# A six-stage decoder on eight cores: the thresholds of the ternary weights move from VectorE to GpSimd

**Trace summary.** The page is one execution under the profiler, slowest core; times in us unless marked ns, Lnnn a source line. Parts: engine busy times, 40 slices in busy tenths (PEclk is TensorE's granted clock), DMA queues, the critical chain, the costliest instruction groups (busy, mean ns, idle before and its releaser), DMA issues.

```text
span 360.3 us, 9296 instructions; the slowest of 8 cores (353.5 to 360.3 us)
## 1 busy us (share of the span) xinstructions
PE 324.7 (90%) x3849; PEld 246.5 (68%) x3853; DVE 234.2 (65%) x634; ACT 200.1 (56%) x445; POOL 115.5 (32%) x108
## 2 busy tenths in 40 slices
PE   2975898999999999998789779999999999999994
PEld 1525577789888864443235365988798887699994
DVE  4695888776647684838899940747223589953575
ACT  2493575577537414574996952645837644684230
POOL 2000246626787110099626000141402334041110
PEclk9996599999999999999899957999999999999998
DMA  6735788100000000000010000000000000000001
GB/s 160 211 120 121 223 189 162 30 2 3 0 2 2 2 0 3 0 0 0 16 29 0 3 5 4 4 2 4 2 4 4 4 0 3 1 4 0 2 2 29
DMA packets 11125, 12.13 MB, mean 34 GB/s; under 512 B 3350, under 2 KB 8774, under 8 KB 11084
## 3 DMA queue, kind: packets, MB, share of 16 engines
q1 hardware_dynamic: 10364, 11.22, 12.3%
q10 hardware_dynamic: 720, 0.33, 0.3%
HBM read 11.27 MB, written 0.27 MB: 32 GB/s over the span
## 4 chain that ended last, share of the span: by engine, by line
PE 64%; DVE 14%; DMA 6%; ACT 6%; POOL 3%; issue 3%; SPq 2%; DVEq 0%; ACTq 0%
PE ps L602 6%; DMA quant_n<-in_L_ffn_shared_w 5%; PE ps L879 5%; PE ps L1633 4%; PE ps L1642 4%; PE ps L995 4%; DVE all_lanes L1173 3%; PE ps L227 3%; PE ps L1012 2%; SPq L157 2%; PE ps L978 2%; PE ps L987 2%; POOL all_lanes L1133 2%; DVE delta_qk L1339 2%; PE ps L284 2%
## 5 line engine op out<-in xcount | busy, mean ns | idle before, releaser
L1148 POOL TENSOR_TENSOR delta_norm<-delta_norm,minus_half 128x8 f32<-128x8 f32 x8 | 13.1, 1640 | 76.5 <-DVE delta_norm L1207 76.5
L203 POOL TENSOR_TENSOR rstd<-spread,minus_half 128x1 f32<-128x1 f32 x24 | 13.2, 553 | 58.7 <-DVE spread L196 58.4
L879 PE MATMUL ps<-delta_wv,delta_xT 128*128 128x512 f32 x64 | 31.1, 640 | 0.1
L1173 DVE TENSOR_TENSOR all_lanes<-ps,all_lanes 128x512 f32<-128x512 f32 x32 | 20.2, 684 | 7.4 <-POOL all_lanes L1141 7.2
L879 PEld LDWEIGHTS ps<-delta_wv,delta_xT 128*128 128x128 f32 x64 | 12.8, 205 | 16.1 <-issue 15.2
L1825 POOL TENSOR_TENSOR quant_n<-quant_n,quantised_w 128x576 f32<-128x576 f32 x8 | 11.0, 1408 | 35.4 <-DVE quantised_w L1769 35.4
L1133 POOL TENSOR_TENSOR all_lanes<-delta_upto,delta_gl 128x512 f32<-128x512 f32 x16 | 16.1, 1041 | 18.2 <-DVE delta_beta L1261 18.2
L1339 DVE SCALAR_TENSOR_TENSOR delta_qk<-ps,delta_taps,delta_qk 128x508 f32<-128x508 f32 (+2 forms) x24 | 17.4, 730 | 5.3 <-ACT delta_qk L1320 5.0
L1141 POOL TENSOR_TENSOR all_lanes<-all_lanes,delta_beta 128x1024 f32<-128x1024 f32 x8 | 15.0, 1896 | 11.5 <-ACT all_lanes L1052 11.5
L899 PE MATMUL ps<-all_lanes,delta_after 128*128 128x512 f32 x32 | 16.3, 592 | 0.8 <-DVE delta_qk L1339 0.7
L284 PE MATMUL ps<-ident,window_p 128*128 128x128 f32 x64 | 12.4, 372 | 4.7 <-DVE window_p L353 4.7
(11 more groups left out here) (304 smaller groups left out, 886.4 us busy)
## 6 DMA issues: line engine op xcount, KB each, us to landing
delta_wv<-in_L_attn_conv SPq DMA_DIRECT2D x4, 512.0 KB, 5.5
quant_n<-in_L_ffn_expert_w SPq DMA_DIRECT2D x1, 1024.0 KB, 7.6
early_context_wkv<-in_L_xattn_Wkv SPq DMA_DIRECT2D x1, 512.0 KB, 5.3
routed_w<-in_L_ffn_w1T SPq DMA_DIRECT2D x1, 512.0 KB, 4.3
routed_w<-in_L_ffn_w3T SPq DMA_DIRECT2D x1, 512.0 KB, 3.6
routed_w<-in_L_ffn_w2T SPq DMA_DIRECT2D x1, 512.0 KB, 4.6
early_delta_raw<-in_L_attn_WqkvT SPq DMA_DIRECT2D x2, 256.0 KB, 4.9
delta_wqk<-in_L_attn_WqkvT SPq DMA_DIRECT2D x1, 512.0 KB, 8.4
```

Of the source, the lines that this page charges most:

```text
L203: nc.gpsimd.tensor_tensor(T.rstd[:, b:b + 1], T.spread[:, b:b + 1], T.minus_half[:, 0:1], ALU.pow).then_inc(st.gpsimd[b], 1)
L879: mm = nc.tensor.matmul(bank(T, b, h), D_.xT[:, b, k:k + 128], D_.wv[:, k, 512 * h:512 * h + 512], start=(k == 0), stop=(k == 3))
L1173: mm = nc.vector.tensor_tensor(by_key_head(out[h][:, b, :, :])[:, :, r, :, :], product, by_key_head(D_.gd[h][:, b, :, :])[:, :, r, :, :], ...
```

**Timings so far.**

- median of 3 runs: 363.11 us (362.4 to 363.21)
- profiled execution: 362.17 us, span 360.3 us on the slowest core
- cores: 353.5 to 360.3 us, mean granted clock 0.944 to 0.975
- TensorE matmul: 324.7 us busy, 90% of the span
- VectorE: 234.2 us, 65%
- ScalarE: 200.1 us, 56%
- GpSimd: 115.5 us, 32%
- chain that ended last: PE 64%, DVE 14%, DMA 6%, ACT 6%, POOL 3%

**Task.**

```python
def _bit_quant(W):
    scale = jnp.clip(jnp.mean(jnp.abs(W), axis=-1, keepdims=True), 1e-05, None)
    w_q = jnp.clip(jnp.round(W / scale), -1.0, 1.0) * scale
    return W + jax.lax.stop_gradient(w_q - W)
...
sw1, sw2 = (_bit_quant(shared_w1), _bit_quant(shared_w2))
ew1, ew2 = (_bit_quant(expert_w1), _bit_quant(expert_w2))
h1 = jax.nn.silu(jnp.einsum('btd,efd->ebtf', h, ew1))
eo = jnp.einsum('ebtf,edf->ebtd', h1, ew2)
```

**Modification.** The two `cut` steps are issued by GpSimd in front of the `apply` step of their set, with the same instruction, operands and tiles. `apply` waits for the `cut` of its own engine. The four merge strings are new, so the order of the steps differs on all four engines. Their first parts are shown.

```diff
-    "quant": {"vector": "borders decay.0 decay.1 decay.2 mask_keys scale.0 half.0 cut.0 split.0 split.1 split.2 split.3 decay.3 scale.1 half.1 cut.1",
+    "quant": {"vector": "borders decay.0 decay.1 decay.2 mask_keys scale.0 half.0 split.0 split.1 split.2 split.3 decay.3 scale.1 half.1",
               "scalar": "sign.0 decay_exp sign.1 scale_out",
-              "gpsimd": "apply.0 apply.1 taps.0 taps.1 taps.2 taps.3"},
+              "gpsimd": "cut.0 apply.0 cut.1 apply.1 taps.0 taps.1 taps.2 taps.3"},
...
     "tensor": (
-        "12010323023120320322120302323132301301201210312310320223130132132321030012102313010212222230130331223320031300"
+        "11023032023032012032032310231023123023023012312301213013232302131212300201301212101301232220121032333213320113302"
...
     "vector": (
-        "01112022031323030213002w23123020w3w3w2w0w1w2w3w20w231w12w32ww232w1w3203230312332023110301031110020101201331221"
+        "01011012233232w0303120023203021230320w3w1wwww2w311102w23w30213020332030ww2w32320023w20302311021213131211321311"
...
     "gpsimd": (
-        "1203w2233w0011w23021322231033ww01001w1230120321031120303212233001122233030110123231001"),
+        "1023ww320230ww1132ww02132221033311100w0w320121032010332102312233001122332003110122331010"),
...
+        def cut(m):
+            def step():
+                pool.wait_ge(*st.done("vector", f"half.{m}"))
+                for r in range((R1, R2)[m]):
+                    mm = nc.gpsimd.tensor_scalar(absolute[m][:, r, :], absolute[m][:, r, :], half[m][:, r:r + 1], scale[m][:, r:r + 1], ALU.is_gt, ALU.mult)
+                mm.then_inc(st.gpsimd[0], 1)
+            return step
+
         def apply(m):
             def step():
-                pool.wait_ge(*st.done("vector", f"cut.{m}"))
+                pool.wait_ge(*st.done("gpsimd", f"cut.{m}"))
                 pool.wait_ge(*st.done("scalar", f"sign.{m}"))
```

More of the change, by code:

```diff
@@ L85 @@
     "tensor": (
-        "12010323023120320322120302323132301301201210312310320223130132132321030012102313010212222230130331223320031300"
-        "310101101011230321c3010c1cc2c0102312023013c1ccc012301320323232023201213232312310310210120230320312310320203102"
-        "31232320313101202021021201230123131303230230213102010231210313023132021231302103133013210321021010300300012111"
-        "101"),
+        "11023032023012032032310231023123023023012312301213013232302131212300201301212101301232220121032333213320113302"
@@ L90 @@
+        "011300010010123132c30101cc213cc02102021013c3cc0c12032130232303232320112323212301310210102032021332310320032032"
+        "32323210311021012320123210101201213203032301232010132012131032321230310213210320121030122331330130100301111010"
+        "010"),
     "scalar": (
-        "1020302i2133s10ss2ssssw232210233003s2w3s1103w1230211320301221023i3321320323110001212301301222i201330133ii00010"
-        "1113223c01c01cg0ccc23c10c23c12031c2310wccccc01cc3202310332i2232023123103212310102310320203123i1023023012332231"
@@ L93 @@
-        "0130201012120123012313022321303021301300132110213201333123021010000111"),
+        "10300212332ss10ss2s0sw3022332i0s3w102131s230si1w22031323102330332112213202w030011021121013222301231303131100i0"
+        "103232ci0101gc3cc23c1ccc02c012013c0c23c10ccccc21303i2013223i3203232123012123011301020321203i320320323123203210"
+        "3101210312012100122102332123003321130321300112102012321033331010110100"),
     "vector": (
-        "01112022031323030213002w23123020w3w3w2w0w1w2w3w20w231w12w32ww232w1w3203230312332023110301031110020101201331221"
@@ new lines @@
+        "30200011222221103333223122222211101000031233323312013213011013330003110200223301322313332203223120130230000011"
+        "01101101011101ggggcggggcggggggggcccgggggcggcgccccc220011cc3cc3ccciciicciciciiiiiiiiiiii002i23iiiiiiii3iiiii1ii"
+        "i1i3i2iiiii2ii0iiii3i12i22ii33iii3iiiii01ii2iiiii0003230111232223031322221223023132200302213131320000233003231"
+        "01211113020232121221030312120333130222312303311202112030331113303100021312001130213131310122000121103130010000"
+        "10"),
@@ L1763, in half_step @@
             return step
[L1765 to L1771, removed]
         def mask_keys():
@@ L1814, in vector @@
         return steps | {f"split.{k}": split(k) for k in range(4)} | {f"{name}.{m}": f(m) for m in range(2) for name, f in
-                                                                     (("scale", scale_step), ("half", half_step), ("cut", cut))}
+                                                                     (("scale", scale_step), ("half", half_step))}
     def gpsimd(pool):
+        def cut(m):
[5 more added lines that the diff above has]
+            return step
         def apply(m):
             def step():
-                pool.wait_ge(*st.done("vector", f"cut.{m}"))
+                pool.wait_ge(*st.done("gpsimd", f"cut.{m}"))
                 pool.wait_ge(*st.done("scalar", f"sign.{m}"))
@@ L1837, in taps @@
             return step
-        return {f"apply.{m}": apply(m) for m in range(2)} | {f"taps.{k}": taps(k) for k in range(4)}
+        return {f"cut.{m}": cut(m) for m in range(2)} | {f"apply.{m}": apply(m) for m in range(2)} | {f"taps.{k}": taps(k) for k in range(4)}
     return {"scalar": scalar, "vector": vector, "gpsimd": gpsimd, "sync": sync}, {"scalar": sizes_scalar}
```

**Predicted.** It took TensorE to bound the kernel where the change acts, with 1.77 us idle between 40 and 80 us. Sum: 363.1 - 0.9 (freer VectorE) + 0.3 (delayed norms) = 362.5 us, range 359.4 to 366.2 us.

**Outcome.** The kernel now needs 3.3% more time.

The kernel after the change takes 374.49 us (median of 4 executions) against 362.75 us before, a ratio of 1.0327 with a 95% interval of 1.0245 to 1.0409: slower by some 12 us. The profiled execution took 371.85 us, with a span of 370.1 us. The ratio rests on two of the four, 376.01 and 372.96 us: it leaves out 422.71 us and the profiled 371.85 us, in which the cores of one die took longer at a lower clock than those of the other. All four executions lie above all four of the kernel before (361.79 to 363.21 us).

What follows compares the result with a forecast made beforehand.

Steps and rivals of the forecast that it cites:

- the price of a threshold on GpSimd: Both threshold steps, at GpSimd's multiply rate of 2.4 ns per element: 5.6 us each, up to 10 us for the first.
- has little else to do: First threshold step with its multiply on GpSimd: starts by 38.3 us, ends near 50 us, when GpSimd is mostly free.
- 0.3 us: Charge for one sequence starting its context stage later, its norms behind GpSimd's second block of 11 to 13 us.
- strongest way to the other side: GpSimd's block delays one sequence's norms or slows VectorE's copies; TensorE waits some 3 us, 365.5 us; slower overall 0.37.
- the gain of 0.9 us from a freer VectorE: Between 40 and 80 us, 7.69 us leaves VectorE; about half of TensorE's 1.77 us idle time is won.
- about 2 us either way: Later stages, the other 280 us: the new merged order shifts them by about 2 us, sign unreadable.

**Why the prediction was wrong.**

I predicted 362.5 us, with a range of 359.4 to 366.2 us. The kernel takes 374.49 us. The cause has two parts, long thresholds on GpSimd and a lower clock that the new late order brings, and both had been priced near zero.

**The main cause is GpSimd's thresholds.** They took 13.98 and 10.83 us there, against 4.70 and 2.99 us on VectorE, and what stands behind them waited. With the thresholds moved and every order left as before, the kernel took 379.17 us, 1.0418 times the time before. The new orders of the early stages work round part of it. With those, and with the old order of the later stages, it took 369.74 us (1.0205), and with the thresholds put back on VectorE, 365.80 us (1.0053). Of the 3.3% that the change costs, 2.05% stands in the early stages: 1.5% is the thresholds and 0.5% the new early order. The other 1.2% (1.0327 against 1.0205) comes from the new order of the later stages, through a lower granted clock. This is one way of taking the change apart; another one, given below, makes the late order the larger part.

**The step that failed first is the price of a threshold on GpSimd.** The prediction took 5.6 us for each of the two steps, from the rate of GpSimd's multiply, and up to 10 us for the first. Even the upper end is below the 13.98 us measured, and for the second, which took 10.83 us, there was none. An instruction of 128 elements takes 13.98 / 18 = 0.78 us and one of 256 elements 10.83 / 9 = 1.20 us, which is 3.3 ns per element on top of 0.35 us. VectorE did the same instructions in 0.26 and 0.33 us. The prediction had priced it from two other instructions on GpSimd, a multiply of 576 elements and a power of one. The Trainium skill, GPSIMD Engine Reference, section Engine selection, says that one-input elementwise work is "roughly line-rate" on GpSimd. The measured 3.3 ns per element and 3.0 to 3.6 times VectorE's time speak otherwise for a compare and multiply with two per-partition operands, and the measurement decides.

**The second step that failed is that the first block ends where GpSimd "has little else to do".** It ran from 35.5 to 55.1 us, not to 50 us. In the new order the norms of three lanes (the four sequences of a core are its lanes) stand behind it, and VectorE had their inputs at 46 us. VectorE then waited 9.03 us for them and TensorE 7.91 us for VectorE. Behind the second block, which ended at 74.6 us, TensorE waited another 5.05 us, this time for the multiplied weights that its own order transposes next, in the context stage. TensorE's idle time between 40 and 80 us went from 1.77 to 13.24 us. With the gain ahead of them, from 20 us on, it grew by 8.24 us. The prediction charged 0.3 us, for the norms behind the second block, and nothing for those behind the first or for the transposes. It had named the right mechanism as its strongest way to the other side, but with some 3 us.

**The third is the gain of 0.9 us from a freer VectorE.** It did not show. VectorE was busy 8.23 of 20 us between 40 and 60 us, where it had been busy 16.84 us, and it stood still for 9.03 us in one wait for GpSimd. Taking 7.69 us off an engine is worth nothing when the work reappears as 24.8 us on an engine whose results it needs.

**The fourth is "about 2 us either way" for the later stages.** The order of the later stages alone, with all else as before, made the kernel 369.76 us against 363.36 us. On some cores the clock falls to half, 1.2 GHz, for about 20 us from about 260 us on. The four cores with it spanned 364.1 to 367.7 us and the two without any such stretch 348.7 and 354.7 us, so the new order is faster by several us where the clock holds and slower where it does not, and the slowest core is what counts. A new order of instructions was treated as noise around zero, though it decides which stretches run at which clock.

That the half clock belongs to the late order, and not to the early waits, is shown: it was absent in all four kernels with the old late order, two of which had GpSimd's waits, and present in all four with the new one, each by one profiled execution. On each of two chips kernels with the old and with the new late order were run, and they differed in this way. What in that order brings it is open. The candidate is a block of 8.5 us in which TensorE is busy with matmuls on 32*32 or 64*64 of its 128*128 array: the old order has no such block longer than 3.8 us from 250 us on, and all 21 long stretches began inside it. Yet other cores passed it at the full clock, and no run took it apart. With TensorE held for 1.8 us inside that block the stretch came on all eight cores, where it had been on four. The Trainium skill, TensorE: Matmul & The Clock Gate, Part 1, describes a clock that drops to 1.2 GHz after idleness. The stretch that the kernel before already has, 207 to 221 us on core 0, agrees with that: TensorE was busy 2.12 of 5 us between 205 and 210 us. The one at 260 us does not follow idleness, since it began with TensorE busy 4.91 of 5 us, though with matmuls on a part of its array.

The parts do not add up. The thresholds alone cost 4.2% in the old order and 1.5% in the new early order, and with the new late order as well, moving them adds 1.0327 - 1.0213 = 1.1%, which the intervals do not tell from zero. Taken apart that way round, the new late order costs 6.4 us, the new early order on top of it 373.23 - 369.76 = 3.5 us, and the thresholds what is left. So it is shown that the thresholds on GpSimd cost time by themselves, but how many of the 12 us are theirs depends on the orders that they are combined with.

**What to carry to other kernels.**

Price an operation on a new engine from a row of that operation on that engine. Where none exists, take the range from every nearby row and ask what the time would be at its upper end, in particular what waits in that engine's program behind the block, since an engine that runs in order turns a long block into a wait of every short step behind it. When instruction orders are changed along with the work, separate the two: put the old order of one part of the program together with the new order of the other, and read the granted clock of every core, not only the span.

**What was not expected of the hardware.**

Eight cores with the same program and the same order differ in whether the clock falls. In the kernel with only the late order new, cores 1, 3, 4 and 7 kept 1.00 from 240 to 280 us, and core 5 had 0.50 from 260 to 280 us with TensorE busy 20.00 of 20 us. In the profiled executions all stretches of over 15 us after 240 us began between 252 and 265 us, in all four kernels with the new late order.
